# Causal attention's diagonal steps cut into halves, in a macaron block on eight cores

### What is the reference?

```python
x = x + 0.5 * ffn(layernorm(x))      # fp4(x) @ fp4(w_gate).T, fp4(x) @ fp4(w_up).T, silu(gate) * up, fp4(h) @ fp4(w_down).T
x = x + attention(layernorm(x))
x = x + 0.5 * ffn(layernorm(x))
# attention: 16 query heads of 8 elements, 4 groups of keys and values, 4 query heads for each group
q, k = rope(q / norm(q)), rope(k / norm(k))
scores = einsum('bhqd,bhkd->bhqk', q, k) / sqrt(8)
scores = where(tril(ones(T, T)), scores, -1e30)      # causal
out = einsum('bhqk,bhkd->bhqd', softmax(scores), v)
out = out.reshape(B, T, 128) @ w_o
```

### Which lines change?

A diagonal step of 128 keys by 128 queries is cut by halves of 64 queries. Late queries (64 to 127) are scored against all 128 keys, with 256 columns for each group. Early queries (0 to 63) are scored against the 64 early keys alone: two groups are stacked on the 128 partitions, by a copy of the transposed keys (kT_spread) in which each group's rows hold its keys in one half of the columns and zeros in the other, and the products then have 64 rows and 256 columns. The step's first exponential covers 128x1024 (late queries of two groups, early queries of all four), its second 128x512. Weighing has eight products of 256 columns, four with 128 rows and four with 64; the stacked odd groups need their values in the lower partitions (v_low, made by copy_v). Masks: tiles 0 and 1 by products ahead of the scores, both halves; tiles 2 and 3 by products for the early queries and one GpSimd select of 128x1024 each for the late ones, in place of two selects for each of tiles 1 to 3. All probabilities have a place of their own, in place of a ring of 8.

The first ScalarE table load by hand (Silu) stands ahead of the first evacuation, which is a Copy, and no longer behind it. The written orders of all engines are new, many small operations have changed engine (rotate of tiles 0 and 2 and three of the "low" parts from VectorE to GpSimd, three of four value evacuations and both VectorE output evacuations to ScalarE), and all PSUM banks are new. The number of keep_clock products is 26 before and after; none of them lies within attention any longer.

The diff, its core:

```diff
-    STEPS = [(t, kt) for t in range(NT) for kt in (t, *range(t))]
+    STEPS = [(0, 0), (1, 1), (1, 0), (2, 2), (2, 1), (2, 0), (3, 3), (3, 1), (3, 0), (3, 2)]
+    DIAGONAL = [STEPS.index((t, t)) for t in range(NT)]
+    PROB_COLS = [(G - G // 4 if t == kt else G) * J * P for t, kt in STEPS]
+    PROB_AT = [sum(PROB_COLS[:m]) for m in range(len(STEPS))]
...
+    MASKED = (True, True, False, False)
+    VALUES_FIRST = {"V": 3, "A": 0}
+    HIDDEN_FIRST = 0
+    SPREAD_FIRST = {"V": 2, "G": 0}
...
+        late_probs = lambda t, g, n=1: probs[:, PROB_AT[DIAGONAL[t]] + g * J * HALF:PROB_AT[DIAGONAL[t]] + (g + n) * J * HALF]
+        early_probs = lambda t, pair, n=1: probs[:, PROB_AT[DIAGONAL[t]] + (G + pair) * J * HALF:
+                                                    PROB_AT[DIAGONAL[t]] + (G + pair + n) * J * HALF]
...
-                pool.affine_select(out=hide[:, :], in_=hide[:, :], compare_op=ALU.is_ge, fill=HIDE, base=0,
-                                   pattern=[[1, P]], channel_multiplier=-1).then_inc(hide_made, 1)
+                for n, (rows, of, base) in enumerate(((slice(0, P), 0, HALF), (slice(0, HALF), 1, 0), (slice(HALF, P), 1, 0))):
+                    part = hide[rows, of * HALF:(of + 1) * HALF]
+                    if n:
+                        pool.wait_ge(hide_made, n)
+                    pool.affine_select(out=part, in_=part, compare_op=ALU.is_ge, fill=HIDE, base=base,
+                                       pattern=[[1, HALF]], channel_multiplier=-1).then_inc(hide_made, 1)
...
-            def hide_later(n, *passed):
-
-                t, pair = n // 2, n % 2
-                m = STEPS.index((t, t))
-                behind_vector(passed)
-                pool.wait_ge(*s_exp.done(2 * m + pair))
-                chunk = cols(probs, m % RING * 2 + pair, PAIR * J * P).rearrange("p (h q) -> p h q", q=P)
-                pool.affine_select(out=chunk, in_=chunk, compare_op=ALU.is_ge, fill=0.0, base=0,
-                                   pattern=[[0, PAIR * J], [1, P]], channel_multiplier=-1).then_inc(s_sel.of(n), 1)
-
...
+            def hide_later(t):
+
+                pool.wait_ge(*s_exp.done(2 * DIAGONAL[t] + 1))
+                pool.wait_ge(*s_exp.done(2 * DIAGONAL[t]))
+                chunk = by_half(late_probs(t, 0, G))
+                pool.affine_select(out=chunk, in_=chunk, compare_op=ALU.is_ge, fill=0.0, base=HALF,
+                                   pattern=[[0, G * J], [1, HALF]], channel_multiplier=-1).then_inc(s_sel.of(t), 1)
+
+            def spread_k(t):
+
+                pool.wait_ge(*s_kTe.done(t))
+                if t == SPREAD_FIRST["G"]:
+                    pool.wait_ge(halves_made, G)
+                pool.tensor_tensor(cols(kT_spread, t, P).rearrange("p (x k) -> p x k", x=2),
+                                  kT[:, t * P:t * P + HALF].bitcast(F32).unsqueeze(1).to_broadcast([P, 2, HALF]),
+                                  own_half[:, :].rearrange("p (x k) -> p x k", x=2), ALU.mult).then_inc(s_kspread.of(t), 1)
...
-            load_weights(); evac_x0(0); load_table(0, ACT.Silu); square_x(0); magnify(qw, 0); evac_x0(1)
...
-            exp(0); exp(1); exp(2); exp(3); exp(4); exp(5); exp(6); exp(7); exp(8); exp(9); exp(10); exp(11)
...
+                if m not in DIAGONAL:
+                    at = PROB_AT[m] + part * PAIR * J * P
+                    out, scores = probs[:, at:at + PAIR * J * P], psum[:, first:first + PAIR * 512]
+                elif part == 0:
+                    out = probs[:, PROB_AT[m]:PROB_AT[m] + 2 * G * J * HALF].rearrange(
+                        "p (e b x) -> p e b x", e=2, b=G)[:, :, 0:PAIR, :]
+                    scores = psum[:, first:first + PAIR * 512].rearrange("p (b e x) -> p e b x", b=PAIR, e=2)
+                else:
+                    out = late_probs(t, PAIR, PAIR).rearrange("p (b x) -> p b x", b=PAIR)
+                    scores = psum[:, first:first + PAIR * 512].rearrange("p (b e x) -> p e b x", b=PAIR, e=2)[:, 0, :, :]
...
+            def copy_v(t):
+                act.wait_ge(*s_v.done(t))
+                act.activation(odd_values(v_low, t, slice(HALF, P)), odd_values(v_sb, t, slice(0, HALF)),
+                               ACT.Copy).then_inc(s_vlow.of(t), 1)
+
+            load_weights(); load_table(0, ACT.Silu); evac_x0(0); square_x(0); magnify(qx, 0); magnify(qw, 0)
...
-            def hide_keys(n, *emptied):
-
-                t, pair = n // 2, n % 2
-                free(emptied)
-                if n == 0:
+            def hidden_halves(t, signal_first):
+                if t == signal_first:
                     pe.wait_ge(ident16_made, 1)
-                    pe.wait_ge(hide_made, 1)
-                first = SCORE_BANK[2 * STEPS.index((t, t)) + pair]
+                    pe.wait_ge(hide_made, 3)
+
+            half_masks = lambda lo, n: hide[:, lo * HALF:(lo + n) * HALF].rearrange(
+                "p (e q) -> p e q", q=HALF).unsqueeze(2).to_broadcast([P, n, J, HALF])
+            by_head = lambda ap: ap.rearrange("p (e j q) -> p e j q", j=J, q=HALF)
+
+            def hide_a(t, *emptied):
+
+                free(emptied)
+                hidden_halves(t, HIDDEN_FIRST)
+                for pair in range(PAIR):
+                    if MASKED[t]:
+                        pe.matmul(by_head(bank(SCORE_BANK[2 * DIAGONAL[t]] + pair)), ident16[:, :], half_masks(0, 2),
+                                  start=True, stop=False)
+                    else:
+                        pe.matmul(by_head(early_scores(t, pair)), ident16[:, :], half_masks(1, 1), start=True, stop=False)
+
+            def hide_b(t, *emptied):
+
+                free(emptied)
+                hidden_halves(t, HIDDEN_FIRST)
+                for g in range(PAIR, G):
+                    pe.matmul(by_head(late_scores(t, g)), ident16[:, :], half_masks(0, 1), start=True, stop=False)
+
+            group_rows_of = lambda g: slice(g * ROWS, (g + 1) * ROWS)
+            by_queries = lambda t, rows: cols(qT, t, J * P)[rows, :].rearrange("p (j q) -> p j q", j=J)
+
+            def late_queries(t, g, start, stop):
+                return pe.matmul(by_half(late_scores(t, g)), kT[group_rows_of(g), t * P:(t + 1) * P],
+                                 by_queries(t, group_rows_of(g))[:, :, HALF:P], start=start, stop=stop)
+
+            def score_ready(t, kt):
+
+                pe.wait_ge(*s_kTe.done(kt))
+                pe.wait_ge(*s_qTe.done(t))
+
+            def diagonal_a(t, *emptied):
+
+                pe.wait_ge(*s_kspread.done(t))
+                pe.wait_ge(*s_qTe.done(t))
+                free(emptied)
                 for g in range(PAIR):
-                    pe.matmul(bank(first + g).rearrange("p (h q) -> p h q", q=P), ident16[:, :],
-                              hide[:, :].unsqueeze(1).to_broadcast([P, J, P]), start=True, stop=False)
+                    late_queries(t, g, False, False)
+                for pair in range(PAIR):
+                    rows = slice(pair * HALF, (pair + 1) * HALF)
+                    ins = pe.matmul(by_half(early_scores(t, pair)), cols(kT_spread, t, P)[rows, :],
+                                    by_queries(t, rows)[:, :, 0:HALF], start=False, stop=True)
+                ins.then_inc(s_score.of(2 * DIAGONAL[t]), 1)
+
+            def diagonal_b(t, *emptied):
+                score_ready(t, t)
+                free(emptied)
+                for g in range(PAIR, G):
+                    ins = late_queries(t, g, not MASKED[t], True)
+                ins.then_inc(s_score.of(2 * DIAGONAL[t] + 1), 1)
...
-            transpose_k(1, s_v.done(2)); transpose_q(1); keep_clock(2, 6, s_kTe.done(1)); score(2, s_exp.done(0))
-            score(3); score(4, s_exp.done(1)); weigh(0, s_v.done(3)); transpose_k(2, s_exp.done(2)); transpose_q(2)
-            score(5, s_exp.done(3)); keep_clock(2, 2, s_kTe.done(2)); score(6, s_exp.done(4)); score(7)
...
+                weighed_half = lambda g, lo: weighed_rows(t, g).rearrange("p (j q) -> p j q", j=J)[:, :, lo:lo + HALF]
+                for g in range(G):
+                    pe.matmul(weighed_half(g, HALF), values(v_sb, t, g), by_half(late_probs(t, g)),
+                              start=m == FIRST_STEP[t], stop=False)
+                for g in range(G):
+                    ins = pe.matmul(weighed_half(g, 0), values(v_low if g % PAIR else v_sb, t, g)[half_rows(g), :],
+                                    by_half(early_probs(t, g // PAIR))[half_rows(g), :, :], start=False,
+                                    stop=m == LAST_STEP[t])
...
+            hide_b(0, s_v.done(2), s_kTe.done(0)); diagonal_b(0); diagonal_a(0); score(4); hide_a(1, s_exp.done(1))
+            diagonal_a(1); weigh_diagonal(0); transpose_q(2, s_exp.done(4)); transpose_k(2); hide_b(1); diagonal_b(1)
+            hide_a(2, s_exp.done(2)); score(5, s_pve.done(0), s_v.done(3)); score(10, s_kTe.done(2)); diagonal_a(2)
```

(71 more changed lines are left out.)

312 lines of the change are left out of this document (176 added, 136 removed).

### Where does the old version spend its time?

The page is one execution under the profiler, slowest core; times in us unless marked ns, Lnnn a source line. Parts: engine busy times, 40 slices in busy tenths (PEclk is TensorE's granted clock), DMA queues, the critical chain, the costliest instruction groups (busy, mean ns, idle before and its releaser), DMA issues.

```text
span 69.6 us, 1409 instructions; the slowest of 8 cores (69.1 to 69.6 us)
## 1 busy us (share of the span) xinstructions
PE 62.6 (90%) x387; PEld 39.9 (57%) x387; DVE 57.3 (82%) x233; ACT 52.3 (75%) x127; POOL 39.2 (56%) x84
## 2 busy tenths in 40 slices
PE   0999987999999899999998999989999998899960
PEld 0989673544768688655352426347322377789850
DVE  0167999999999999999899698677988898989940
ACT  2458658865668998999999998899999597547300
POOL 5712889887765939833494902737920653484200
PEclk9999999999999999999999999999999999999999
DMA  0877100000000000000000000000000000010111
GB/s 0 218 123 212 29 10 0 0 0 5 0 14 5 0 0 0 0 0 0 0 0 0 5 0 0 9 0 0 0 0 0 0 0 9 0 38 0 36 39 38
DMA packets 2535, 1.38 MB, mean 20 GB/s; under 512 B 352, under 2 KB 2528, under 8 KB 2528
## 3 DMA queue, kind: packets, MB, share of 16 engines
q1 hardware_dynamic: 2384, 1.23, 6.8%
q10 hardware_dynamic: 144, 0.07, 0.5%
HBM read 1.03 MB, written 0.26 MB: 19 GB/s over the span
## 4 chain that ended last, share of the span: by engine, by line
PE 48%; DVE 21%; issue 10%; POOL 8%; ACT 5%; DMA 4%; DVEq 0%; POOLq 0%
PE psum L984 14%; PE psum L972 7%; PE psum L880 5%; PE psum L889 5%; PE psum L926 4%; DMA wraw<-in_L_ffn_w_gate 4%; POOL wa L336 4%; DVE psum L578 3%; PE psum L866 2%; PE psum L898 2%; PE psum L872 2%; POOL rstd L349 2%; POOL xq L342 2%; DVE qp L740 1%; PE psum L946 1%
## 5 line engine op out<-in xcount | busy, mean ns | idle before, releaser
L538 ACT ACTIVATE probs<-psum 128x1024 f32<-128x1024 f32 x20 | 19.2, 1026 | 0.3 <-PE psum L972 0.2
L827 PE MATMUL psum<-ident 128*128 128x128 f32 x52 | 10.6, 332 | 1.9 <-POOL ident L322 1.9
L984 PE MATMUL psum<-probs,v_sb 128*32 128x512 f32 x80 | 10.4, 603 | 0.2 <-issue 0.2
L827 PEld LDWEIGHTS psum<-ident 128*128 128x128 f32 x52 | 9.1, 242 | 2.5 <-POOL ident L322 1.9
L407 POOL TENSOR_SCALAR_AFFINE_SELECT probs<-probs 128x1024 f32<-128x1024 f32 x6 | 6.6, 1127 | 4.7 <-DVE kp L745 2.1
L336 POOL TENSOR_TENSOR ha<-h,hinv 128x352 f32<-128x352 f32 (+1 forms) x8 | 5.5, 691 | 3.6 <-DVE hinv L588 3.4
L880 PE MATMUL psum<-wT,xT 128*128 128x352 f32 (+2 forms) x20 | 7.0, 430 | 0.3
L349 POOL TENSOR_TENSOR rstd<-vareps,half 128x1 f32<-128x1 f32 x8 | 4.3, 550 | 4.7 <-ACT square L485 4.7
L889 PE MATMUL psum<-wT,xT 128*128 128x352 f32 (+2 forms) x20 | 6.7, 415 | 0.0
L972 PE MATMUL psum<-qT,kT 32*128 32x512 f32 x40 | 6.2, 493 | 0.1
L342 POOL TENSOR_TENSOR hq<-ht,hscale 128x352 f32<-128x352 f32 (+1 forms) x6 | 4.3, 722 | 3.1 <-DVE ht L604 3.1
(11 more groups left out here) (132 smaller groups left out, 159.0 us busy)
## 6 DMA issues: line engine op xcount, KB each, us to landing
out<-x_out SPq DMA_DIRECT2D x4, 64.0 KB, 1.6
wraw<-in_L_ffn_w_gate SPq DMA_DIRECT2D x1, 192.0 KB, 2.8
wraw<-in_L_ffn_w_up SPq DMA_DIRECT2D x1, 192.0 KB, 4.7
x<-x_in SPq DMA_DIRECT2D x3, 64.0 KB, 4.0
wraw<-in_L_ffn_w_down SPq DMA_DIRECT2D x1, 176.0 KB, 3.9
wqkv_sb<-in_L_attn_w_qkv SPq DMA_DIRECT2D x1, 96.0 KB, 3.7
x<-x_in ACTq DMA_DIRECT2D x1, 64.0 KB, 2.3
wo_sb<-in_L_attn_w_o SPq DMA_DIRECT2D x4, 16.0 KB
```

The lines of the kernel that those rows point to most:

```text
L538: act.activation(probs[:, at:at + PAIR * J * P], psum[:, first:first + PAIR * 512], ACT.Exp, scale=ATT_SCALE).then_inc(s_exp.of(n), 1)
L827: pe.matmul(bank(place, P), ident[:, :], ident[:, :], start=True, stop=True)
L984: ins = pe.matmul(bank(PV_BANK[t])[g * ROWS:(g + 1) * ROWS, :], cols(v_sb, kt * G + g, ROWS), group_probs(m, g), start=m == FIRST_STEP[t], ...
```

### How long did it take before?

| | before |
|---|---|
| time, median of 3 runs | 71.76 us (71.5 to 71.87) |
| span of the profiled execution | 69.6 us (69.1 to 69.6 over the cores) |
| TensorE matmul busy | 62.6 us, 90% |
| VectorE busy | 57.3 us, 82% |
| ScalarE busy | 52.3 us, 75% |
| GpSimd busy | 39.2 us, 56% |
| granted TensorE clock, slices of the span | 0.9 or more in all 40 |
| chain that ended last | PE 48%, DVE 21%, issue 10%, POOL 8%, ACT 5%, DMA 4% |

### What was expected?

It took ScalarE and TensorE as both full in mid-attention, neither's saving counting alone. Savings of 0.4 us (start), 0.2 (before attention) and 0.8 (attention) summed to 1.4 us less: 70.4 us, between 69.3 and 71.8.

### Faster or slower?

Slower: a run takes 1.4% more time than it did.

The changed kernel is slower: 72.5 us (median of 4 runs, 72.32 to 72.77) against 71.63 us for the kernel before in the same comparison (median of 4, 71.3 to 71.87). The ratio is 1.0145 with a 95% interval of 1.0101 to 1.0188. In the profiled executions the span went from 69.6 to 70.6 us.

What follows compares the result with a forecast made beforehand.

Steps and rivals of the forecast that it cites:

- ScalarE would lose 1.8 us of exponentials less 0.3 us of copies: Attention: cutting the second exponential in four diagonal steps saves ScalarE 1.8 us, 1.3 us in the gapless run; copies return 0.3.
- the stage's 0.8 us: Attention: the saving entered in the sum for the whole stage, from an expected 0.7 to 1.1 us.
- TensorE would lose 1.1 us net inside attention, so that both full engines are relieved: Attention: TensorE has about 1.1 us less net work, needed because neither full engine's saving counts without the other's.
- The two pairs of idle products: Attention, TensorE: two groups of idle products go, 8 instructions at 0.2 us, minus 1.6 us.
- The scores were counted by columns: Attention, TensorE: a diagonal step's scores go from 2048 to 1536 columns, 0.15 us less each, 0.6 us in all.
- Weighing, counted as equal: Attention, TensorE: weighing has the same columns in more, smaller products, with no time added or saved.
- The masks were counted with 1.0 us more: Attention, TensorE: masks grow from 4 products' worth to 8 at 0.25 us each, plus 1.0 us.
- GpSimd loses four selects which were not on the path: GpSimd: four selects go, but they were not on the path, so no time was entered for them.
- Extra mask work on a full TensorE costs its own length: Attention: the added mask products were charged to TensorE, busy 11.69 of 12 us, at their full 1.0 us.
- The start and the stage before attention give 0.6 us: Start: one table load fewer, 0.4 us; before attention VectorE's load falls about as ScalarE's grows, 0.2 us.
- The last stage is the same work, zero: Last stage: the same work in another order, so no change in time.
- The way to the other side: Attention entry: early diagonal scores wait for spread transposed keys behind GpSimd work, TensorE stalls, about 72.4 us; chance of slower 0.12.

### Why was the prediction wrong?

The forecast was 70.4 us, 1.4 us faster; the kernel came out 0.9 us slower, at 72.5 us against 71.63. The main cause of the measured outcome is what the halves need for hiding keys in tiles 1 to 3. With all of it taken out, mask products and the two GpSimd selects, the changed kernel took 71.31 us in place of 72.5 us, 1.2 us less and ratio 0.9974 to the kernel before. The kernel before had six such selects, and without them it took 71.43 us against 71.45: they were free. So the change took masks that cost nothing and made them cost 1.2 us. That is about half of the 2.3 us between 1.4 us faster and 0.9 us slower. The other half is gain that never came: even without those masks the changed kernel was only 0.2 us faster than the kernel before in the same comparison (71.31 us against 71.51).

Point by point:

- **ScalarE would lose 1.8 us of exponentials less 0.3 us of copies.** Right in mechanism and size for the exponentials: they went from 19.2 to 17.5 us of busy time on the page. But the gapless run of twelve exponentials in the middle of attention did not end earlier (42.58 us, 42.39 before). ScalarE had a copy (0.21 us) and an evacuation of queries (0.60 us) more among them and waited 0.35 and 0.15 us for TensorE, which is as much as three shorter exponentials were to save. What halves are worth was less than the stage's 0.8 us: with no masks in tiles 1 to 3, halves in place of whole diagonals took 69.2 us of span in place of 69.6 us, in the mean of the cores with full clock.
- **TensorE would lose 1.1 us net inside attention, so that both full engines are relieved.** This step failed, in each of its terms; they add up to 1.2 us, not 1.1. The two pairs of idle products (their results are read by nobody), 1.6 us of the sum, were free: with these alone taken out, the kernel before took 71.50 us, ratio 0.9999, and TensorE waited 0.83 and 0.40 us for VectorE in their place. An engine that is busy with idle work is not full. The scores were counted by columns, 0.6 us less, and took about 0.8 us more: a whole step's four products on four row groups overlap and take 0.44 us together from start to start, while four of half the columns take 0.32 us and the two with 64 rows 0.31 us. Weighing, counted as equal, went from 1.00 to 1.14 us in each diagonal step. The masks were counted with 1.0 us more and took about 1.4 us more, because a mask product of 256 columns takes 0.16 us where one of 512 takes 0.25 to 0.27. Dividing a group's busy time by its count, or its columns, prices neither the overlap nor that half the columns take more than half the time.
- **GpSimd loses four selects which were not on the path.** True of the old selects and blind to the new ones. The two that are left start as soon as their exponentials are done, at 40.07 and 48.55 us, just where VectorE divides tile 1's and tile 2's results. The divisions took 1.01 and 1.11 us in place of 0.29, and TensorE waited behind both. With the selects held until the divisions were done, the only thing changed, the divisions took 0.29 us and the kernel 72.00 us: 0.5 us of the loss. In the kernel before, the selects stood in GpSimd's order behind named steps of VectorE (its `passed` argument, which the diff removes) and no division was stretched.
- **Extra mask work on a full TensorE costs its own length.** Only in part. Taking 1.48 us of mask products away gave 0.2 us while the selects stayed, and taking the selects as well gave 1.0 us more: work and waits on TensorE cover one another, and neither is priced alone. With all masks made by TensorE instead, the waits went and 1.1 us of products came, and the point behind all of attention, the last hyperbolic tangent of the second block's first part, came at 57.44 us, where it was 57.45.
- **The start and the stage before attention give 0.6 us.** They gave nothing. The table load did go, the first evacuation came 0.3 us earlier (3.90 us, 4.19 before) and the first square 0.4 us, as forecast (5.52, 5.89), but the first exponential starts at 30.89 us, and 30.95 before (30.74 to 30.89 over the cores, 30.42 to 30.95 before). In the changed kernel the chain that ended last goes over VectorE and GpSimd alone from 11.9 to 34.1 us, so ScalarE's earlier start had nothing to move there.
- **The last stage is the same work, zero.** It came out 0.6 us shorter, 13.15 us against 13.78 from that last tangent to the end of the span. Without this the span would have grown by 1.6 us and not by 1.0. What shortened it was not tested.
- **The way to the other side** was named as a wait of the early scores for the spread keys at the entry to attention, with about 72.4 us. The side was right and the number close by luck: the entry is as early as it was, and the loss arises behind the first twelve exponentials, more than 10 us later.

### What carries over to other kernels?

Before you halve products to save columns, read from the trace what a whole set takes from start to start, not what its columns cost: products on different row groups overlap, and half the columns can take more than half the time. Before you credit the removal of idle work, take it out alone: it may stand in a wait. And when an operation moves on an engine that is off the path, look at what it will run beside: a 1.15 us select on GpSimd stretched a 0.29 us division on VectorE to its own end, twice, and holding the select back by one explicit wait kept them apart.

### What did the runs show of the hardware?

The same kernel in the same execution had cores with different clocks. In the changed kernel with whole diagonals and no masks in tiles 1 to 3, all eight cores run the same program, and TensorE waited 0.71 and then 0.46 us on core 0 and on core 3 alike. On core 3 the granted clock was then 0.50 (the 1.2 GHz level) from 34 to 37 us and the core ended 1.5 us later; on core 0 it stayed at 1.00. Busy time by stretch (us, then PE, PEld, DVE, ACT, POOL, granted clock), core 3 and then core 0:

```profile
34.00:35.00 1.00, 1.00 (x8) 0.00 (x0) 0.10 (x1) 1.00 (x2) 0.98 (x3) 0.50 0.00 0
```

```profile
34.00:35.00 1.00, 1.00 (x13) 0.53 (x5) 0.52 (x2) 1.00 (x2) 1.00 (x4) 1.00 0.00 0
```

The fall stood behind these waits on cores 2 to 4, and five cores with the same waits kept their clock. In the kernel before without its idle products TensorE waited 0.83 and 0.40 us in the same part of attention and the granted clock of every core stayed at 0.996 or more over the span, in all ten executions. So a wait of this length does not decide it by itself, and what does was not tested. The slowest core sets the time, so three cores of eight at a lower clock cost the whole kernel 1.5 us.

Second, time and span can part. With all masks made on TensorE the median time rose by 0.8 us over the changed kernel, while the longest core's span was 70.6 to 71.0 us in both; the time exceeded that span by 2.2 to 2.8 us in place of 1.7 to 1.8 us. No run here shows where that lies.
